# Gather pacing in the first layer of a four-layer graph network: POOL waits for landings instead of marks of VectorE

## The chip, the cores and the metric

One core of one Trainium2 chip runs the whole program. The metric is the device time of one execution in microseconds, the median of several runs. The engines are named as in the profile: PE is TensorE, DVE is VectorE, ACT is ScalarE, POOL is GpSimd, SP is SyncE.

## What is computed

Four graph layers follow one another on 3,125 nodes with 64 features and 100,000 edges sorted by destination; after each layer comes a residual addition and a layer norm. The change touches the first layer alone, a gated attention:

```python
Kh = (x @ Wk.T + bk).reshape(n, H, D)
Vh = (x @ Wv.T + bv).reshape(n, H, D)
Ee = (edge_attr @ We.T + be).reshape(-1, H, D)
score = (Kh[src] * Qh[dst] * (1.0 / np.sqrt(D)) * Ee).sum(-1)
score = jnp.exp(jnp.clip(score, -5.0, 5.0))
msg = Vh[src] * score[..., None]
wV = jax.ops.segment_sum(msg, dst, num_segments=n)
...
x = _layernorm(x + _L0_gnn_ref(...), axis=-1)
```

The rows of K and V that belong to an edge's source, `Kh[src]` and `Vh[src]`, are fetched from a table in device memory by gathers.

## The kernel before

The edges are cut into G = 98 groups of 1,024 edges, eight tiles (C = 8) of 128 edges each. One row of the table `kv_tab` holds a node's key and value, 2 x 64 floats, 512 bytes. One gather (line 634, issued by POOL) fetches 128 such rows, 64 KB, for one tile into the tile `kv` (the trace calls it `shared`); a group has eight gathers. Four slots (RS = 4) hold groups in flight: `kv`, the indices `idx` and the edge features each exist four times.

All engines walk the groups in the same order, each with its own program, with a loop of four groups that is written out slot by slot. They meet at semaphores:

- SP loads a group's indices (line 542, 4 KB) and edge features (line 614, 256 KB) as soon as VectorE has finished the group four before it (`slot_free`).
- POOL (lines 622 to 639) waits for the indices (`idx_in`) and issues the eight gathers. Each adds 16 to the slot's semaphore `kv_in` when it has landed.
- VectorE (lines 687 to 737) waits for all eight gathers and for TensorE's product, multiplies (L704, L712), reduces (L714, L716), forms the messages (L725), adds counts (L698), makes the next group's one-hot rows (L676, L683), and ends a group with the addition to the sums (L736), which frees the slot.
- ScalarE takes the exponential (L780) and prepares the next group (L764, L766, L770, L776); TensorE turns, multiplies and sums (L795 to L852).

VectorE marks two points of each group on the semaphore `half_done`: once at its second product (L712) and once at the messages (line 728). It begins at 3. POOL waits for a mark ahead of the first four gathers of a group and for another ahead of the last four: the first four wait for the messages of the group two before, the last four for the second product of the group before. After each of its waits POOL carries out `pass_on`, an addition to a semaphore that nobody waits for, so the wait stands ahead of the gather and not on it. At the layer's end POOL subtracts the counts of the four `kv_in` again.

In the last layer POOL issues gathers of 264-byte rows (66 floats, line 2265) in fours and waits for all four to land; there the wait is followed by the next gather, with no `pass_on` between:

```python
if j % 4 == 3 or j == tiles_of(i) - 1:

    pool.wait_ge(rows3[s], 16 * (UT * (i // SLOTS) + j + 1))
```

Of the kernel before, what the change touches and what calls it, by code (L numbers as in the profile page):

```python
# [16 lines left out]
C = 8  # L17
# [11 lines left out]
RS = 4  # L29
# [36 lines left out]
def build(nc, x, src, dst, edge_attr_2, edge_attr_64, Wq, bq, Wk, bk, We, be, Wv, bv,  # L66
          attn_w, W_fc, W_attn, W_edge, W_e2n, W_m1, W_m2, out):
    ctx = ExitStack()
    with ctx:
# [9 lines left out]
        def short_sem(name):  # L79


            return nc.alloc_semaphore(name=name)
# [496 lines left out]
        def uses(s):  # L579
# [2 lines left out]

        begun = short_sem("a_begun")
        slot_free, idx_in = short_sem("a_slot_free"), [short_sem(f"a_idx{s}") for s in range(RS)]
        ea_in, kv_in = [short_sem(f"a_ea{s}") for s in range(RS)], [short_sem(f"a_kv{s}") for s in range(RS)]
        hot_ok, ea_t, ea_ts, hot_t, hot_ts = short_sem("a_hot"), short_sem("a_eaT"), short_sem("a_eaTs"), short_sem("a_hotT"), short_sem("a_hotTs")
        ee_ok, qd_ok, sc_ok, ex_ok, msg_ok, sum_ok = (short_sem("a_ee"), short_sem("a_qd"), short_sem("a_score"), short_sem("a_exp"), short_sem("a_msg"), short_sem("a_sum"))
        cleared, q_in = short_sem("a_cleared"), short_sem("a_queries")
        key_ok, lo_ok, count_ok, bank_free = short_sem("a_key"), short_sem("a_lo"), short_sem("a_count"), short_sem("a_count_added")
        count_clear = short_sem("a_count_cleared")  # L590

        half_done = short_sem("a_half_done")
        loop_sems = [begun, slot_free, *idx_in, *ea_in, hot_ok, ea_t, ea_ts, hot_t, hot_ts, ee_ok, qd_ok, sc_ok, ex_ok, msg_ok, sum_ok,
                     cleared, q_in, key_ok, lo_ok, count_ok, bank_free, count_clear, half_done]
        nc.clear_and_free_semaphores(early_sems)
        with nc.Block() as block:
            @block.sync
# [21 lines left out]
            @block.gpsimd  # L619
            def _(pool):  # L620
                nj = sweeps(pool, 1)
                with pool.Fori(0, nj) as j:
                    def gather(g, s, m):

                        pool.wait_ge(half_done, (j * G + g) * 2 + 1)
                        pass_on(pool)
                        pool.wait_ge(idx_in[s], (j * uses(s) + m) * 16)
                        pass_on(pool)
                        for c in range(C):
                            if c == C // 2:  # L630

                                pool.wait_ge(half_done, (j * G + g) * 2 + 2)
                                pass_on(pool)
                            nc.gpsimd.indirect_dma_start(  # L634
                                kv[:, s, c, :], None, kv_tab, bass.IndirectOffsetOnAxis(ap=idx[:, s, c:c + 1], axis=0)
                            ).then_inc(kv_in[s], 16)

                    each(pool, gather)
                    forget_rows(pool, kv_in, slot_free, cleared, (j + 1) * G + RS)

            @block.vector
            def _(dve):
                nj = sweeps(dve, 1)

                dve.sem_inc(slot_free, RS)
                dve.sem_inc(half_done, 3)
                dve.sem_inc(cleared, 1)
                nc.vector.memset(count_i[:, 0:NT * 2 * D], 0)
                nc.vector.memset(msg[:, :, D:D + 1], 1.0)
                nc.vector.memset(qwin[:, :, :, :], 0.0)  # L650
                nc.vector.memset(ones_b[:, :], 1.0)
                rest = be_row[:, :]
                for k in range(BF):
                    nc.vector.tensor_copy(be_part[:, k, :], rest)
                    dve.drain()
                    if k + 1 < BF:
                        nc.vector.tensor_tensor(be_rest[:, k, :], rest, be_part[:, k, :], ALU.subtract)
                        dve.drain()
                        rest = be_rest[:, k, :]
                nc.vector.tensor_scalar(be_rest[:, 0, :], be_part[:, 0, :], ident[0:BF, 0:1], None, ALU.mult)  # L660
                dve.drain()
                for k in range(1, BF):
                    nc.vector.scalar_tensor_tensor(be_rest[:, k % 2, :], be_part[:, k, :], ident[0:BF, k:k + 1], be_rest[:, (k - 1) % 2, :], ALU.mult, ALU.add)
                    dve.drain()
                nc.vector.tensor_copy(be_parts[:, :, :], bc(be_rest[:, (BF - 1) % 2, :], 1, C))
                reset_windows(dve, True)
                dve.sem_inc(bank_free, 2)
                dve.wait_ge(count_clear, 1)
                with dve.Fori(0, nj) as j:
                    dve.wait_ge(cleared, j + 1)  # L670
                    pass_on(dve)
                    start_sweep(dve, begun, True)

                    def node_hots(g, s, m):

                        nc.vector.tensor_tensor(hots[:, s % 2, :, :], bc(dst_rel[:, bass.ds(g, 1), :].rearrange("p g c -> p (g c)"), 2, W),  # L676
                                                bc(iota[:, 0:W], 1, C), ALU.is_equal).then_inc(hot_ok, 1)

                    def key_hots(g, s, m):

                        keys = tile_key[:, bass.ds(g, 1), :].rearrange("p g c -> p (g c)")
                        for c in range(C):
                            last = nc.vector.tensor_scalar(key_hot[:, c, :], iota_key[:, :], keys[:, c:c + 1], None, ALU.is_equal)  # L683
                        last.then_inc(key_ok, 1)

                    def front(g, s, m):
                        node_hots(g, s, m)
                        key_hots(g, s, m)

                    def step(g, s, m, after):  # L690

                        n = j * G + g + 1

                        def add_counts(q):

                            at = count[:, :, bass.ds(group_at[q], WC)]
                            dve.wait_ge(count_ok, j * (G * GG) + g * GG + q + 1)
                            nc.vector.tensor_tensor(at, at, bank[6 + q % 2][:, 0:KC].rearrange("p (h w) -> p h w", w=WC),  # L698
                                                    ALU.add).then_inc(bank_free, 1)

                        kvs = kv[:, s, :, :]
                        dve.wait_ge(kv_in[s], m * (16 * C))
                        dve.wait_ge(ee_ok, n)
                        nc.vector.tensor_tensor(prod[:, :].rearrange("p (c f) -> p c f", c=C),  # L704
                                                bank[3][:, :].rearrange("p (c f) -> p c f", c=C), kvs[:, :, 0:D], ALU.mult)
                        b, *group_at = nc.values_load_multi_w_load_instructions(
                            base_i[0:1, bass.ds(g, 1), 0:1 + GG].rearrange("a g k -> a (g k)"), engines=[mybir.EngineType.DVE],
                            min_val=0, max_val=NP,
                            skip_runtime_bounds_check_because="start_sweep keeps them within 0 and NP")[1]
                        dve.drain()  # L710
                        dve.wait_ge(qd_ok, n)
                        nc.vector.tensor_tensor(prod[:, :], prod[:, :], bank[4][:, :], ALU.mult).then_inc(half_done, 1)  # L712
                        dve.drain()
                        nc.vector.tensor_reduce(score[:, :], prod[:, :].rearrange("p (a d) -> p a d", d=DH), AX.X, ALU.add)  # L714
                        dve.drain()
                        nc.vector.tensor_scalar(score[:, :], score[:, :], -5.0, 5.0, ALU.max, ALU.min).then_inc(sc_ok, 1)  # L716

                        add_counts(0)
                        if after:

                            node_hots(*after)
                        dve.drain()
                        add_counts(1)
                        dve.wait_ge(ex_ok, n)
                        nc.vector.tensor_tensor(msg[:, :, 0:D].rearrange("p c (h d) -> p c h d", h=H),  # L725
                                                kvs[:, :, D:2 * D].rearrange("p c (h d) -> p c h d", h=H),
                                                bc(expo[:, :].rearrange("p (c h) -> p c h", h=H), 3, DH), ALU.mult).then_inc(msg_ok, 1)
                        dve.sem_inc(half_done, 1)
                        for q in range(2, GG):
                            dve.drain()  # L730
                            add_counts(q)
                        if after:

                            key_hots(*after)
                        dve.wait_ge(sum_ok, n)
                        nc.vector.tensor_tensor(acc[0:D + 1, bass.ds(b, W)], acc[0:D + 1, bass.ds(b, W)], bank[5][0:D + 1, 0:W], ALU.add).then_inc(slot_free, 1)  # L736
                        dve.drain()

                    pipelined(dve, front, step)
# [2230 lines left out]
```

## Time and profile before

| | us |
|---|---|
| median of 3 runs | 2118.65 (2118.61 to 2127.87) |
| profiled execution | 2120.02 |
| span of its trace | 2118.2 |
| first layer's gathers, first start to last start | 51.7 to 1061.6 |

Busy time and share of the span: TensorE 1470.2 us (69%), VectorE 1359.5 (64%), POOL 1286.9 (61%), ScalarE 1035.6 (49%). These shares are means over four layers with different limits. The layer in question is the first half of the span; it has to be read by itself, in the rows further down: which engine is ever idle there, and on what.

### The profile page before, as it was taken

To read this page: it belongs to the slowest core of one execution; us is meant where nothing else is said; L and a number is where in the kernel's file an instruction comes from. 1 tells how busy PE (TensorE), PEld (TensorE's weight loads), DVE (VectorE), ACT (ScalarE), POOL (GpSimd) and SP (SyncE) were. 2 spreads that over 40 slices of the span, in tenths; PEclk is the share of its full clock that TensorE was granted. 3 is DMA by queue.
4 is the path that set the end of the run, shared out by engine and by line. 5 is a ranking of instruction groups with operands and counts; after the bars stand their busy time and mean duration, and the time that the engine had idled before them with its cause. 6 is when DMAs were issued, how large, how long until landed. Compare 5 with 4: busy or idle time off the path is not lost. (4 is left out here: it accounts for less than half of the span.)

```text
span 2118.2 us, 45174 instructions
## 1 busy us (share of the span) xinstructions
PE 1470.2 (69%) x13291; PEld 1254.7 (59%) x13291; DVE 1359.5 (64%) x3516; ACT 1035.6 (49%) x2313; POOL 1286.9 (61%) x1384
## 2 busy tenths in 40 slices
PE   3577666767666676676758937856777777777773
PEld 3456555555555555555548817756767666777763
DVE  5777777777777777777778868855544444444433
ACT  3444444445444444544449117824655555555550
POOL 1677777777777777777729104626555555555551
PEclk8788888888888888888869968957877787777775
DMA  6223333333333323233212000041111111111110
GB/s 119 78 80 81 80 79 84 80 80 79 80 80 84 79 79 80 79 83 82 68 52 78 25 2 2 13 128 50 42 42 41 41 43 41 42 42 42 22 22 21
DMA packets 126435, 128.43 MB, mean 61 GB/s; under 512 B 81779, under 2 KB 89127, under 8 KB 126044
## 3 DMA queue, kind: packets, MB, share of 16 engines
q0 software_dynamic: 37824, 64.91, 13.8%
q1 hardware_dynamic: 62934, 54.96, 8.4%
q10 hardware_dynamic: 25542, 6.81, 1.4%
q8 instruction: 80, 1.31, 0.2%
q14 instruction: 55, 0.45, 0.1%
HBM read 116.63 MB, written 9.93 MB: 60 GB/s over the span
## 5 line engine op out<-in xcount | busy, mean ns | idle before, releaser
L634 POOL DMA_INDIRECT shared<-kv_tab,idx x784 | 766.1, 977 | 290.3 <-issue 238.3
L2265 POOL DMA_INDIRECT count<-att_tab,count x302 | 292.1, 967 | 242.1 <-DMA count<-att_tab,count 133.4
L837 PE MATMUL bank<-key_hot,lo_hot 128*128 128x350 f16 x784 | 189.2, 347 | 300.4 <-DVE count L698 234.8
L837 PEld LDWEIGHTS bank<-key_hot,lo_hot 128*128 128x128 f16 x784 | 55.9, 98 | 390.1 <-issue 374.8
L698 DVE TENSOR_TENSOR count<-count,bank 128x350 f32 x392 | 205.2, 524 | 83.0 <-issue 46.0
L770 ACT ACTIVATE lo_dist<-iota_neg,tile_lo 128x128 f16<-128x128 f32 x784 | 238.5, 390 | 0.0
L683 DVE TENSOR_SCALAR key_hot<-iota_key,tile_key 128x350 f16<-128x350 f16 x784 | 196.2, 321 | 0.0
L2624 ACT ACTIVATE shared<-shared 128x128 f32<-128x128 bf16 x384 | 164.9, 484 | 35.2 <-PE bank L2769 29.2
L2769 PEld LDWEIGHTS bank<-shared 128*128 128x128 f32 x768 | 150.6, 253 | 16.7 <-issue 5.7
L704 DVE TENSOR_TENSOR prod<-bank,shared 128x512 f32<-128x512 f32 x98 | 67.7, 691 | 143.8 <-DMA shared<-kv_tab,idx 109.1
L2769 PE MATMUL bank<-shared 128*128 128x150 f32 x768 | 156.9, 362 | 3.8 <-ACT shared L2624 3.7
L852 PE MATMUL bank<-hots,msg 128*65 128x64 f32 x1568 | 155.2, 275 | 0.0
L852 PEld LDWEIGHTS bank<-hots,msg 128*65 128x65 f32 x1568 | 154.6, 191 | 0.4 <-DVE msg L725 0.4
L812 PE MATMUL bank<-webd,eaT 128*128 128x128 f32 x784 | 149.6, 352 | 0.6 <-ACT eaT L764 0.6
L764 ACT ACTIVATE eaT<-bank 128x512 f32<-128x512 f32 x98 | 58.6, 598 | 177.0 <-issue 177.0
L780 ACT ACTIVATE expo<-score 128x32 f32<-128x32 f32 x98 | 22.5, 229 | 245.0 <-DVE score L716 245.0
L812 PEld LDWEIGHTS bank<-webd,eaT 128*128 128x128 f32 x784 | 138.2, 265 | 1.0 <-ACT eaT L764 1.0
L2809 PE MATMUL bank<-count,tab 128*66 128x88 f32 x1200 | 133.3, 290 | 0.0
L2265 POOL DMA_INDIRECT g_edge<-att_tab,count x96 | 90.8, 946 | 69.1 <-DMA g_edge<-att_tab,count 42.1
L2800 PE MATMUL bank<-shared,count 128*68 128x6 f32 x604 | 64.9, 248 | 94.2 <-DVE shared L2466 93.2
L2809 PEld LDWEIGHTS bank<-count,tab 128*66 128x66 f32 x1200 | 129.1, 181 | 0.9
L776 ACT ACTIVATE lo_hot<-lo_dist,small 128x1024 f16<-128x1024 f16 x98 | 112.5, 1148 | 25.5 <-issue 25.4
(523 smaller groups left out, 3098.8 us busy)
## 6 DMA issues: line engine op xcount, KB each, us to landing
shared<-in_edge_attr SPq DMA_DIRECT2D x97, 256.0 KB, 3.1
shared<-kv_tab,idx POOLq DMA_INDIRECT x784
shared<-lo_tab SPq DMA_DIRECT2D x24, 512.0 KB, 3.8
count<-att_tab,count POOLq DMA_INDIRECT x302, 2.4
qwin<-q_tab ACTq DMA_DIRECT2D x196, 16.0 KB
kv_tab<-count SPq DMA_DIRECT2D x1, 1600.0 KB, 10.4
idx<-in_src SPq DMA_DIRECT2D x97, 4.0 KB, 1.5
g_edge<-att_tab,count POOLq DMA_INDIRECT x96, 2.4
```

What stands on the lines that cost most here:

```text
L634: nc.gpsimd.indirect_dma_start(kv[:, s, c, :], None, kv_tab, bass.IndirectOffsetOnAxis(ap=idx[:, s, c:c + 1], axis=0)).then_inc(kv_in[s], 16)
L683: last = nc.vector.tensor_scalar(key_hot[:, c, :], iota_key[:, :], keys[:, c:c + 1], None, ALU.is_equal)
L698: nc.vector.tensor_tensor(at, at, bank[6 + q % 2][:, 0:KC].rearrange("p (h w) -> p h w", w=WC), ALU.add).then_inc(bank_free, 1)
L770: nc.scalar.activation(lo_dist[:, c, :], iota_neg[:, :], ACT.Abs, bias=los[:, c:c + 1])
L776: nc.scalar.activation(lo_hot[:, :, :], lo_dist[:, :, :], ACT.Relu, bias=edge_col, scale=-EDGE).then_inc(lo_ok, 1)
L812: nc.tensor.matmul(bank[3][:, q * P:(q + 1) * P], eaT[:, q * P:(q + 1) * P], webd[:, :], start=q == 0, stop=False, skip_group_check=True)
L837: last = nc.tensor.matmul(bank[6 + q % 2][:, 0:KC], lo_hot[:, c, :], key_hot[:, c, :], start=i == 0, stop=i == GT - 1)
L852: last = nc.tensor.matmul(bank[5][0:D + 1, 0:W], msg[:, c, :], hots[:, s % 2, c, :], start=c == 0, stop=c == C - 1)
L2265: nc.gpsimd.indirect_dma_start(ring[s][:, j, 0:D + 2], None, att_tab[1], bass.IndirectOffsetOnAxis(ap=src_i[:, t:t + 1], axis=0)).then_inc ...
L2624: nc.scalar.activation(low_w[:, n % LOW_RING, :], low_dist[:, n % LOW_RING, :], ACT.Relu, bias=p, scale=minus_p).then_inc(low_ok, 1)
L2769: nc.tensor.matmul(into[:, 0:NT * QW].rearrange("p (h w) -> p h w", w=QW)[:, :, bass.ds(at[j], TW)], low_w[:, n % LOW_RING, :], keys_w[:, ...
L2809: last = nc.tensor.matmul(sum_of[0:D + 2, 0:UW], tab[:, h, 0:D + 2], blocks[:, i % 2, h, :], start=h == 0, stop=h == NT - 1, skip_group_ch ...
```

## The change

POOL no longer waits for marks, and VectorE no longer makes them. A slot's gathers now count on two semaphores: the first three of each four on `kv_first` (96 a group), the fourth of each four on `kv_last` (32 a group). After every fourth gather POOL waits until the three before it have landed, then carries out `pass_on`. VectorE waits for both semaphores where it waited for one. At the layer's end POOL subtracts from eight semaphores instead of four.

```diff
-        half_done = short_sem("a_half_done")
+        STREAK = 4
+        KV_LAST = 16 * C // STREAK
+        KV_FIRST = 16 * C - KV_LAST
...
                     def gather(g, s, m):
 
-                        pool.wait_ge(half_done, (j * G + g) * 2 + 1)
-                        pass_on(pool)
                         pool.wait_ge(idx_in[s], (j * uses(s) + m) * 16)
                         pass_on(pool)
                         for c in range(C):
-                            if c == C // 2:
-
-                                pool.wait_ge(half_done, (j * G + g) * 2 + 2)
-                                pass_on(pool)
                             nc.gpsimd.indirect_dma_start(
                                 kv[:, s, c, :], None, kv_tab, bass.IndirectOffsetOnAxis(ap=idx[:, s, c:c + 1], axis=0)
-                            ).then_inc(kv_in[s], 16)
+                            ).then_inc((kv_last if c % STREAK == STREAK - 1 else kv_first)[s], 16)
+                            if c % STREAK == STREAK - 1:
+
+                                pool.wait_ge(kv_first[s], m * KV_FIRST - 16 * (C - 1 - c) * (STREAK - 1) // STREAK)
+                                pass_on(pool)
 
                     each(pool, gather)
-                    forget_rows(pool, kv_in, slot_free, cleared, (j + 1) * G + RS)
+                    pool.wait_ge(slot_free, (j + 1) * G + RS)
+                    pass_on(pool)
+                    for s in range(RS):
+                        nc.gpsimd.inc_swdge_sem([kv_first[s]], [uses(s) * KV_FIRST], mode="sub")
+                        nc.gpsimd.inc_swdge_sem([kv_last[s]], [uses(s) * KV_LAST], mode="sub")
+                    pool.sem_inc(cleared, 1)
...
-                dve.sem_inc(half_done, 3)
...
-                        dve.wait_ge(kv_in[s], m * (16 * C))
+                        dve.wait_ge(kv_first[s], m * KV_FIRST)
+                        dve.wait_ge(kv_last[s], m * KV_LAST)
...
-                        nc.vector.tensor_tensor(prod[:, :], prod[:, :], bank[4][:, :], ALU.mult).then_inc(half_done, 1)
+                        nc.vector.tensor_tensor(prod[:, :], prod[:, :], bank[4][:, :], ALU.mult)
...
-                        dve.sem_inc(half_done, 1)
```

On POOL, before, the second and third slots of the loop stand as follows (a wait that is named at a row stands ahead of it; ISA and REGISTER_ALU are register work):

```order
L625 ISA
L634 DMA shared<-kv_tab,idx 128x128 [waits a_half_done,a_idx1]
L634 DMA shared<-kv_tab,idx 128x128 x3
L632 REGISTER_ALU
L634 DMA shared<-kv_tab,idx 128x128 [waits a_half_done]
L634 DMA shared<-kv_tab,idx 128x128 x3
L625 ISA
L627 ISA [waits a_half_done]
L634 DMA shared<-kv_tab,idx 128x128 [waits a_idx2]
```

And after the change, the same slots:

```order
L631 DMA shared<-kv_tab,idx 128x128 [waits a_kv_first0,a_idx1]
L631 DMA shared<-kv_tab,idx 128x128 x3
L631 DMA shared<-kv_tab,idx 128x128 [waits a_kv_first1]
L631 DMA shared<-kv_tab,idx 128x128 x3
L628 ISA [waits a_kv_first1]
L631 DMA shared<-kv_tab,idx 128x128 [waits a_idx2]
```

The gathers and their order are the same; each wait for a mark has become a wait for POOL's own three gathers before, and at a group's end it stands ahead of the wait for indices and of the register work.

On VectorE, before, a group's first product (slot 0):

```order
L703 ISA [waits a_kv0]
L704 TENSOR_TENSOR prod<-bank,shared 128x512 [waits a_ee]
L706 ISA
L706 TENSOR_LOAD base_i
L712 TENSOR_TENSOR prod<-prod,bank 128x512 [waits a_qd]
```

And after:

```order
L708 REGISTER_ALU [waits a_kv_first0]
L709 ISA [waits a_kv_last0]
L710 TENSOR_TENSOR prod<-bank,shared 128x512 [waits a_ee]
L712 ISA
L712 TENSOR_LOAD base_i
L718 TENSOR_TENSOR prod<-prod,bank 128x512 [waits a_qd]
```

One wait became two, and no instruction that computes moved.

## Rows read from the trace of the kernel before

**Rows 1.** Costliest lines, 100 to 1040 us: instruction, count | busy us, mean ns | idle before.
```profile
L634 POOL DMA_INDIRECT shared<-kv_tab,idx x736 | 716.8, 974 | 224.2 <-issue 224.2
...
L704 DVE TENSOR_TENSOR prod<-bank,shared 128x512 f32<-128x512 f32 x92 | 63.6, 691 | 134.7 <-DMA shared<-kv_tab,idx 104.2 <-PE bank L814 30.6
```

**Rows 2.** POOL in order of time, and its waits (100 to 1040 us: total, times, longest).
```profile
511.27 0.94 POOL L634 DMA_INDIRECT shared<-kv_tab,idx  x1 [0.30 <-issue]
512.52 0.94 POOL L634 DMA_INDIRECT shared<-kv_tab,idx  x1 [0.30 <-issue]
513.77 0.94 POOL L634 DMA_INDIRECT shared<-kv_tab,idx  x1 [0.30 <-issue]
515.02 0.95 POOL L634 DMA_INDIRECT shared<-kv_tab,idx  x1 [0.30 <-issue]
516.27 1.06 POOL L634 DMA_INDIRECT shared<-kv_tab,idx  x1 [0.30 <-issue]
...
POOL shared L634 <- issue: 224.2, 736, 0.3
```

**Rows 3.** The gather line L634 in the whole trace: durations, idle before, who waited.
```profile
L634 POOL DMA_INDIRECT shared<-kv_tab,idx x784: 940/945/2200, 51.7 to 1061.6; - x196
its engine sat idle before it (us, times) until:
  issue: 238.3, 782
  DMA idx<-in_src: 45.5, 1
  DVE prod L712: 6.5, 1
```

**Rows 4.** In order of time (start, duration): POOL's wait for a mark, layer's start.
```profile
68.03 0.94 POOL L634 DMA_INDIRECT shared<-kv_tab,idx  x1 [0.30 <-issue]
...
74.01 0.69 DVE L712 TENSOR_TENSOR prod<-prod,bank 128x512 f32<-128x512 f32 x1 [1.13 <-PE bank L820]
...
75.48 0.94 POOL L634 DMA_INDIRECT shared<-kv_tab,idx  x1 [6.50 <-DVE prod L712]
```

**Rows 5.** The gather line L2265 of the last layer: idle before, issue to landing.
```profile
its engine sat idle before it (us, times) until:
  DMA count<-att_tab,count: 138.5, 75
...
DMA to landing us min/median/max: 2.3/2.4/4.3
```

**Rows 6.** In order of time: last gather of the first layer, and the layer's end.
```profile
1061.59 1.02 POOL L634 DMA_INDIRECT shared<-kv_tab,idx  x1 [0.30 <-issue]
...
1064.25 0.69 DVE L704 TENSOR_TENSOR prod<-bank,shared 128x512 f32<-128x512 f32 x1 [1.45 <-DMA shared<-kv_tab,idx]
...
1070.74 0.22 DVE L736 TENSOR_TENSOR acc<-acc,bank 65x64 f32 x1 [0.54 <-PE bank L852]
1072.27 0.77 PEld L867 LDWEIGHTS bank<-ident,acc 65*128 65x128 f32 x11 [1.80 <-issue]
```

**Rows 7.** POOL in order of time in the last layer, around one wait.
```profile
1521.12 0.94 POOL L2265 DMA_INDIRECT count<-att_tab,count  x1 [0.30 <-issue]
1522.37 0.94 POOL L2265 DMA_INDIRECT count<-att_tab,count  x1 [0.30 <-issue]
1525.03 0.94 POOL L2265 DMA_INDIRECT count<-att_tab,count  x1 [1.72 <-DMA count<-att_tab,count]
```

**Rows 8.** In order of time: VectorE's last addition of a group and SP's next issue.
```profile
735.02 0.20 DVE L736 TENSOR_TENSOR acc<-acc,bank 65x64 f32 x1
...
735.45 0.33 SPq L542 DMA_DIRECT2D idx<-in_src  x1
```

**Rows 9.** The page's costliest groups: the gather line over the whole span.
```profile
L634 POOL DMA_INDIRECT shared<-kv_tab,idx x784 | 766.1, 977 | 290.3 <-issue 238.3
```

**Rows 10.** The page's DMA issues: count, KB each, median us to landing.
```profile
shared<-in_edge_attr SPq DMA_DIRECT2D x97, 256.0 KB, 3.1
```

More of the change, by code:

```diff
@@ L584, in build @@
         slot_free, idx_in = short_sem("a_slot_free"), [short_sem(f"a_idx{s}") for s in range(RS)]
-        ea_in, kv_in = [short_sem(f"a_ea{s}") for s in range(RS)], [short_sem(f"a_kv{s}") for s in range(RS)]
+        ea_in = [short_sem(f"a_ea{s}") for s in range(RS)]
+        kv_first, kv_last = ([short_sem(f"a_kv_{of}{s}") for s in range(RS)] for of in ("first", "last"))
         hot_ok, ea_t, ea_ts, hot_t, hot_ts = short_sem("a_hot"), short_sem("a_eaT"), short_sem("a_eaTs"), short_sem("a_hotT"), short_sem("a_hotTs")
@@ L590, in build @@
         count_clear = short_sem("a_count_cleared")
-        half_done = short_sem("a_half_done")
+        STREAK = 4
+        KV_LAST = 16 * C // STREAK
+        KV_FIRST = 16 * C - KV_LAST
         loop_sems = [begun, slot_free, *idx_in, *ea_in, hot_ok, ea_t, ea_ts, hot_t, hot_ts, ee_ok, qd_ok, sc_ok, ex_ok, msg_ok, sum_ok,
-                     cleared, q_in, key_ok, lo_ok, count_ok, bank_free, count_clear, half_done]
+                     cleared, q_in, key_ok, lo_ok, count_ok, bank_free, count_clear]
         nc.clear_and_free_semaphores(early_sems)
```

## The prediction

> **What bounds the kernel now.** I read the trace in this order: the costliest lines over the steady part of the first layer, one POOL stretch of that layer, all waits of the gather line, and then three places where a gather or POOL is caught waiting: the layer's start, the layer's end, and the gathers of the last layer.
>
> In the steady part [rows 1] there are 736 gathers, 92 groups of eight, in 716.8 us of busy time and 224.2 us of idle time before them: (716.8 + 224.2) / 92 = 10.23 us a group. The idle time before each gather is 0.30 us and it is put down to "issue", nothing that the trace shows [rows 1, 2]; the longest is 0.3. A gather starts 1.25 us after the one before it, 0.94 + 0.30 [rows 2]. So POOL never waits in the steady part: eight gathers at 1.25 us are 10.0 us and the rest is the lengthening of some gathers (mean 974 ns against 945). VectorE's first product of a group instead sits idle 134.7 us in 92 groups, 1.46 us each, 104.2 of it for the gathers [rows 1]. POOL's issue rate bounds this layer, with the chain through TensorE, ScalarE and VectorE close behind (30.6 us of that idle time ended on TensorE). Whatever keeps POOL from starting a gather lengthens the layer one for one; whatever helps VectorE alone brings nothing.
>
> **The change, part by part.**
>
> *The marks that go.* POOL now waits for two marks of VectorE in a group. Over the whole layer 782 of 784 gathers have only the 0.30 us ahead of them; one waits for its indices, and one waits 6.50 us for a mark, at the start [rows 3, 4]. What is removed is therefore worth 6.50 - 0.30 = 6.2 us, once. VectorE's additions to the marks stand beside its work and it has idle time, so taking them away gives nothing.
>
> *The wait that comes.* After the fourth gather of each four POOL waits until the third has landed. Queued behind that wait on POOL are the next gathers; VectorE's product of the next group waits for those. No row of this layer shows POOL in such a wait, so it is built from three pieces. Count from the start of the third gather. Without a wait, the fourth starts at 1.25 and the next one at 2.50 [rows 2].
>
> First piece, the landing. The gathers of the last layer (264 bytes a row) land 2.3 / 2.4 / 4.3 us (min, median, max) after their issue [rows 5]. In the first layer (512 bytes a row) the last gather of all starts at 1061.59 and VectorE, which waits for it, starts at 1064.25 [rows 6]: 2.66 us, less 0.08 because this gather took 1.02 instead of 0.94, is 2.58, with VectorE's own reaction in it. So the landing lies between 2.40 and 2.58; I take the middle, 2.49. (The Trainium skill, page "DMA: Bandwidth & Descriptors", section "Anatomy of one DMA — SWDGE (gpsimd) path", gives a fixed 2.0 us plus bytes over 436 GB/s; worked out for 64 KB that is an estimate of 2.15 us, and by it the term of this wait below would be 84 us instead of 150. The rows of the last layer, 2.4 us for half the bytes, speak against it.)
>
> Second piece, POOL's reaction. In the last layer the wait stands on the gather itself: the fourth of a four starts at 1522.37 and the next at 1525.03 [rows 7], 2.66 us, of which 2.40 are the landing, so 0.26 from landing to start. In the first layer a wait is followed by an addition to a semaphore (`pass_on`), and only then comes the gather. The one place where POOL is caught in that form is the mark at the start: VectorE's product ends at 74.01 + 0.69 = 74.70, the gather starts at 75.48 [rows 4], 0.78 us. The changed wait has this form, with `pass_on` behind it, so I take 0.78; 0.26 is the other end.
>
> Together the next gather starts at 2.49 + 0.78 = 3.27 instead of 2.50: 0.77 us more a four. The ends are 2.40 + 0.26 - 2.50 = 0.16 and 2.58 + 0.78 - 2.50 = 0.86. There are 196 fours and 195 of them are followed by another gather: 195 x 0.77 = **150 us**.
>
> *The work behind the wait at a group's end.* There a second wait (for the indices), a second `pass_on` and register work stand between the landing and the next gather. Today they run ahead while gathers are queued; behind a wait that really waits they are exposed. No row shows them on POOL; the nearest is SP's, where a wait, its `pass_on` and register work separate the end of VectorE's last addition, 735.22, from SP's issue at 735.45 [rows 8]: 0.23 us. I take 0.23 for each of 97 group ends, **22 us**, with 0 (still run ahead) and 0.46 (a loop's edge as well) as ends: 0 to 45 us.
>
> *Smaller terms.* Gathers beside certain VectorE work are longer: mean 977 against a median of 945 [rows 3, 9], 784 x 0.032 = 25 us in all. A lengthened fourth gather no longer delays anything, because the landing of the third decides; a quarter of 25 is **6 us less** (ends 0 and 25 less). The start gives **6.2 us** back. At the layer's end POOL subtracts from eight semaphores instead of four, before the barrier: VectorE's last addition ends at 1070.96 and TensorE goes on at 1072.27 [rows 6], so four more cost at most 1.3 us; I take **0.6**.
>
> *What hides and what is late next.* The wait of VectorE on two semaphores instead of one costs nothing, since VectorE idles there anyway. POOL can now run up to four groups ahead, as far as indices are loaded; being slower than the chain that uses its rows, it won't. The chain's own period is at most today's 10.23, so it stays covered under a POOL period of 10.23 + 2 x 0.77 + 0.23 - 0.06 = 11.94 us. The other layers have no changed instruction.
>
> *Sum.* 150 + 22 - 6 - 6 + 1 = 161 us. The profiled execution took 2120.0 us (span 2118.2), 1.4 above the median of the runs, 2118.65. So 2120.0 + 161 - 1.4 = 2279.6, rounded **2279 us**, 7.6% slower. The forecast's own ends: landing 2.40 or 2.58 is 195 x 0.09 = 18 either way; register work 22 less or 23 more; lengthening 19 less or 6 more: 2220 to 2326.
>
> **The rivals.**
>
> *Short reaction.* If the gather behind the `pass_on` is taken as quickly as in the last layer, 0.26 instead of 0.78, a four costs 2.49 + 0.26 - 2.50 = 0.25, 49 us in all; with the other terms kept, 49 + 22 - 6 - 6 + 1 = 60, and the time is 2178. For it: the same operation on the same engine shows 0.26. Against: the 6.50 us wait shows 0.78 in the form that the change uses. (The Trainium skill, page "Perfetto Trace Analysis", section "DMA Instruction — SWDGE (GPSIMD)", says that a gather is put into a wait queue before its semaphores are satisfied, which is this rival as long as the gather itself carries the wait; [rows 7] agree with it, [rows 4] do not show it.)
>
> *Hidden wait, not slower.* If the third gather has landed before POOL would take up the next one, the wait costs nothing and the 6.2 us of the start remain: 2118.65 - 6.2 = 2112, or no change if run-ahead of POOL brings nothing at the start either. It decides at a landing of 2.50 - 0.26 = 2.24 us with the short reaction, 1.72 with the long one. The shortest landing in the last layer is 2.3 [rows 5], at the smaller size, so this needs both pieces to be outside what is seen.
>
> *Edge loads beside the third gather.* SP loads 256 KB of edge features per group, 3.1 us to landing [rows 10]. If that load falls on the third gather of a four, its landing goes towards the 4.3 us maximum [rows 5]: at most 1.9 us more, once a group; half of it, 0.95 x 98 = 93, gives 2372. Against: the load is issued once a group, 0.23 us and one index load after VectorE's last addition [rows 8], at a fixed place of the period, and only two of the eight gathers, the third and the seventh, are waited for last.
>
> **How the numbers follow.** Forecast 0.80, short reaction 0.10, hidden wait 0.03, edge loads 0.07. The forecast's ends hold nearly all of its 0.80, so the range has to reach down to the short reaction; that leaves out the two last cases: 2170 to 2330. What a measurement of this kernel can tell from no change is about 0.5%, 10.6 us. Only the hidden wait is not slower than that: faster by over 0.5% 0.01, within 0.5% 0.03, slower 0.96.
>
> **What the changed profile would show.** Gathers of the layer still at a median of 945 ns; the fifth of each group starting 1.07 us after the end of the fourth instead of 0.30, put down to the gathers' landing; the first of a group about 1.3 us after the last of the one before; some 195 such waits; no 6.50 us wait at the start; a period near 11.9 us; VectorE's first product idle for about 3 us a group, nearly always for gathers and no longer for TensorE. The forecast is wrong if the idle time before the fifth gather is near 0.5 (short reaction), if it stays at 0.30 (hidden), or if it is well over 1.1 with landings over 3 us (edge loads), or if the gathers themselves change length.

## The result and the profile after

The changed kernel takes 2292.44 us (median of 10 runs, 2287.85 to 2299.47) against 2118.63 before (10 runs): ratio 1.082, 95% interval 1.0797 to 1.0843. The forecast was 2279, its own ends 2220 to 2326.

The profiled execution took 2294.5 us, its span is 2292.7: 174.5 more than before. The first view is the page's costliest groups, the rows of the gather and of VectorE's first product (count | busy us, mean ns | idle before); they answer [rows 1, 9]. VectorE's product now sits idle 324.4 / 98 = 3.31 us a group, nearly all of it for gathers; forecast about 3.

```profile
L631 POOL DMA_INDIRECT shared<-kv_tab,idx x784 | 768.1, 980 | 466.8 <-issue 232.6
...
L710 DVE TENSOR_TENSOR prod<-bank,shared 128x512 f32<-128x512 f32 x98 | 67.7, 691 | 324.4 <-DMA shared<-kv_tab,idx 320.3
```

The gathers are as long as they were, 768.1 us in all against 766.1. What grew is the idle time ahead of them. The next view is the gather line by itself (answers [rows 3, 5]): duration, first and last start, then its idle time by what ended it (us, times), then issue to landing.

```profile
L631 POOL DMA_INDIRECT shared<-kv_tab,idx x784: 938/944/2196, 58.2 to 1240.1; - x196
its engine sat idle before it (us, times) until:
  issue: 232.6, 619
  DMA shared<-kv_tab,idx: 182.2, 164
  DMA idx<-in_src: 52.0, 1
...
DMA to landing us min/median/max: 2.4/2.5/2.9
```

The wait for a mark at the start (6.5 us in [rows 3]) is gone; waits for POOL's own gathers stand in its place. The row `issue` holds waits too: 619 times 0.305 would be 188.8 us, not 232.6. By the idle times themselves 203 gathers have more than 0.31 us ahead of them: the 195 that follow a wait, and eight others. From the first gather's start to the last one's the layer now takes 1240.1 - 58.2 = 1181.9 us, before 1061.6 - 51.7 = 1009.9: **172.0 us more**. The rest of the 174.5 is no larger than what varies among the kernels below anyway: the first gather waits 6.5 us longer for its indices (52.0 against 45.5; among the kernels anything between 44.5 and 52.1), and the part behind the last gather's start is 4.0 us shorter (1052.6 against 1056.6; among the kernels 1050.0 to 1060.8).

Those 172 us can be read off one line each. Without waits 783 gathers would have 0.305 us ahead of them, 238.8 in all; they have 232.6 + 182.2 = 414.8, so 176.0 more. Plus 2.0 of longer gathers, less the 6.2 of the start, is 171.8.

POOL in order of time (start, duration; in brackets the idle time and what ended it) shows one period of the layer; [rows 2] is the same view before.

```profile
602.42 0.94 POOL L631 DMA_INDIRECT shared<-kv_tab,idx  x1 [1.20 <-DMA shared<-kv_tab,idx]
603.67 0.94 POOL L631 DMA_INDIRECT shared<-kv_tab,idx  x1 [0.30 <-issue]
604.92 0.94 POOL L631 DMA_INDIRECT shared<-kv_tab,idx  x1 [0.30 <-issue]
606.16 0.94 POOL L631 DMA_INDIRECT shared<-kv_tab,idx  x1 [0.30 <-issue]
608.07 1.12 POOL L631 DMA_INDIRECT shared<-kv_tab,idx  x1 [0.96 <-DMA shared<-kv_tab,idx]
609.50 0.94 POOL L631 DMA_INDIRECT shared<-kv_tab,idx  x1 [0.30 <-issue]
610.75 1.02 POOL L631 DMA_INDIRECT shared<-kv_tab,idx  x1 [0.30 <-issue]
612.07 0.94 POOL L631 DMA_INDIRECT shared<-kv_tab,idx  x1 [0.30 <-issue]
614.33 0.94 POOL L631 DMA_INDIRECT shared<-kv_tab,idx  x1 [1.31 <-DMA shared<-kv_tab,idx]
```

This group takes 614.33 - 602.42 = 11.91 us, forecast 11.94. The fifth gather has 0.96 us ahead of it, the first of the next group 1.31; over all groups the means are 0.99 and 1.31. The mean period, 1181.9 x 8 / 783 = 12.08, is longer than the one shown: it has the edge of POOL's loop of four groups and the eight long idle times of the last section in it.

### The profile page after: what moved, and what is told of

It reads as the page before. It is cut to its first block and busy times, and to the rows that moved or that the text cites. A ratio compares the mean times of both kernels' runs of the same rounds, so it can differ in the third digit from the quotient of the medians.

```text
span 2292.7 us, 45005 instructions
## 1 busy us (share of the span) xinstructions
PE 1539.6 (67%) x13291; PEld 1321.1 (58%) x13291; DVE 1354.3 (59%) x3516; ACT 1035.5 (45%) x2313; POOL 1288.9 (56%) x1384
## 3 DMA queue, kind: packets, MB, share of 16 engines
q8 instruction: 80, 1.31, 0.2%
## 5 line engine op out<-in xcount | busy, mean ns | idle before, releaser
L631 POOL DMA_INDIRECT shared<-kv_tab,idx x784 | 768.1, 980 | 466.8 <-issue 232.6
L842 PE MATMUL bank<-key_hot,lo_hot 128*128 128x350 f16 x784 | 203.7, 369 | 399.4 <-DVE count L703 368.1
L710 DVE TENSOR_TENSOR prod<-bank,shared 128x512 f32<-128x512 f32 x98 | 67.7, 691 | 324.4 <-DMA shared<-kv_tab,idx 320.3
L688 DVE TENSOR_SCALAR key_hot<-iota_key,tile_key 128x350 f16<-128x350 f16 x784 | 190.9, 315 | 0.0
L857 PEld LDWEIGHTS bank<-hots,msg 128*65 128x65 f32 x1568 | 186.7, 224 | 0.4 <-DVE msg L731 0.4
L857 PE MATMUL bank<-hots,msg 128*65 128x64 f32 x1568 | 184.6, 308 | 0.0
L817 PE MATMUL bank<-webd,eaT 128*128 128x128 f32 x784 | 160.0, 369 | 0.6 <-ACT eaT L769 0.6
L817 PEld LDWEIGHTS bank<-webd,eaT 128*128 128x128 f32 x784 | 147.4, 280 | 1.0 <-ACT eaT L769 1.0
L2814 PE MATMUL bank<-count,tab 128*66 128x88 f32 x1200 | 128.7, 283 | 0.0
L2814 PEld LDWEIGHTS bank<-count,tab 128*66 128x66 f32 x1200 | 124.5, 175 | 0.9
L2805 PEld LDWEIGHTS bank<-shared,count 128*68 128x68 f32 x604 | 64.9, 217 | 103.9 <-issue 103.9
```

The lines of the kernel that those rows point to most:

```text
L631: nc.gpsimd.indirect_dma_start(kv[:, s, c, :], None, kv_tab, bass.IndirectOffsetOnAxis(ap=idx[:, s, c:c + 1], axis=0)).then_inc((kv_last i ...
L817: nc.tensor.matmul(bank[3][:, q * P:(q + 1) * P], eaT[:, q * P:(q + 1) * P], webd[:, :], start=q == 0, stop=False, skip_group_check=True)
L842: last = nc.tensor.matmul(bank[6 + q % 2][:, 0:KC], lo_hot[:, c, :], key_hot[:, c, :], start=i == 0, stop=i == GT - 1)
L857: last = nc.tensor.matmul(bank[5][0:D + 1, 0:W], msg[:, c, :], hots[:, s % 2, c, :], start=c == 0, stop=c == C - 1)
L2805: last = nc.tensor.matmul(sum_of[0:D + 4, bass.ds(at[t], TW)], ring[j % SLOTS][:, t, :], dh_p[:, j % PS, t, :], start=False, stop=t == til ...
L2814: last = nc.tensor.matmul(sum_of[0:D + 2, 0:UW], tab[:, h, 0:D + 2], blocks[:, i % 2, h, :], start=h == 0, stop=h == NT - 1, skip_group_ch ...
```

## The experiments

They ask whether the price is what the prediction made it: a landing and POOL's reaction, that is the time from the landing to the next gather's start, which end later than the next gather would have started anyway. The rivals are a short reaction, a fixed price of any wait on a landing, and run-ahead of POOL that would hurt without any wait.

### No waits at all

```diff
-                            if c % STREAK == STREAK - 1:
-
-                                pool.wait_ge(kv_first[s], m * KV_FIRST - 16 * (C - 1 - c) * (STREAK - 1) // STREAK)
-                                pass_on(pool)
```

> Neither marks nor landing waits: POOL waits for indices alone, VectorE waits as in the changed kernel. Theory (POOL was at its own pace before, the marks held it up once, at the start): 2112, 6 us under the kernel before, every gather but the first with 0.30 us ahead of it. Rival (POOL, up to four groups ahead, has too many gathers under way and slows, or the marks kept something in step): gathers longer than 945 ns at the median or gaps that come back, 2119 or more.

Measured: 2108.08 us, 0.9962 of the kernel before (0.9942 to 0.9981). The gather line, idle time by what ended it:

```profile
L631 POOL DMA_INDIRECT shared<-kv_tab,idx x784: 940/945/2202, 51.2 to 1056.2; - x196
its engine sat idle before it (us, times) until:
  issue: 238.6, 783
  DMA idx<-in_src: 45.0, 1
```

All 783 gathers behind the first have 0.30 us ahead of them, and at the median they are as long as before (945 ns). First to last start is 1005.0 us, 4.9 under the kernel before. The marks had cost the one wait at the start and nothing else, and nothing that they kept in check shows up without them. This is the fastest of all the kernels here.

### Waiting for two, three or four of each four, and for seven of eight

The counts alone are changed: the gathers that count on `kv_first`, and how many of them are waited for.

```diff
-        KV_LAST = 16 * C // STREAK
+        KV_LAST = 16 * C // 2
...
-                            ).then_inc((kv_last if c % STREAK == STREAK - 1 else kv_first)[s], 16)
+                            ).then_inc((kv_last if c % STREAK >= 2 else kv_first)[s], 16)
...
-                                pool.wait_ge(kv_first[s], m * KV_FIRST - 16 * (C - 1 - c) * (STREAK - 1) // STREAK)
+                                pool.wait_ge(kv_first[s], m * KV_FIRST - 16 * (C - 1 - c) * 2 // STREAK)
```

> POOL waits for the first two of each four instead of the first three; all else as changed. Theory (the price is the landing of the third, 2.49 us after its start, plus POOL's reaction of 0.78): the second lands 1.25 us earlier, so POOL could take up the next gather at 1.24 + 0.78 = 2.02 us after the third's start, before the 2.50 at which it would start anyway. The idle time ahead of a gather goes back to 0.30 and the time to the kernel before less the 6.2 us of the start: 2112, at most 2119. Rival (a wait on landings has a price of its own, wherever it stands): most of the 172 us stays, over 2200.

Measured: 2121.02 us, 1.0019 of the kernel before (1.0001 to 1.0036). The idle time by what ended it:

```profile
L631 POOL DMA_INDIRECT shared<-kv_tab,idx x784: 938/944/2200, 50.6 to 1065.1; - x196
its engine sat idle before it (us, times) until:
  issue: 219.9, 678
  DMA idx<-in_src: 44.5, 1
  DMA shared<-kv_tab,idx: 32.0, 105
```

The fixed price is ruled out: the same 196 waits cost 219.9 + 32.0 - 238.8 = 13.1 us where they cost 176.0 when one gather more is waited for. But the wait isn't quite free, as it was expected to be: 2112, at most 2119, was forecast. The 105 that are put down to landings have no more than the usual 0.305 us ahead of them (32.0 / 105). The excess stands in the row `issue`: 54 gathers right behind a wait, nearly all of them a group's fifth, have up to 0.6 us (together 5 us), and eight single ones have 1.1 to 1.6 (more on these at the end; together 8 us). Waiting for one more instead:

```diff
-        KV_LAST = 16 * C // STREAK
+        KV_LAST = 0
...
-                            ).then_inc((kv_last if c % STREAK == STREAK - 1 else kv_first)[s], 16)
+                            ).then_inc(kv_first[s], 16)
...
-                                pool.wait_ge(kv_first[s], m * KV_FIRST - 16 * (C - 1 - c) * (STREAK - 1) // STREAK)
+                                pool.wait_ge(kv_first[s], m * KV_FIRST - 16 * (C - 1 - c))
...
-                        nc.gpsimd.inc_swdge_sem([kv_last[s]], [uses(s) * KV_LAST], mode="sub")
...
-                        dve.wait_ge(kv_last[s], m * KV_LAST)
```

> POOL waits for all four of each four instead of the first three. Theory: what is waited for starts 1.25 us later and lands 1.25 us later, so each of the 195 waits costs 1.25 us more: 0.99 us of idle time ahead of a group's fifth gather become 2.24, and the time 2292 + 244 = 2536. Rival (the wait's price is mostly fixed): under 2400.

Measured: 2544.46 us (one run, expected 2536). POOL in order of time, around a group's fifth gather and the next group's first:

```profile
600.91 1.07 POOL L631 DMA_INDIRECT shared<-kv_tab,idx  x1 [0.30 <-issue]
604.23 1.06 POOL L631 DMA_INDIRECT shared<-kv_tab,idx  x1 [2.25 <-DMA shared<-kv_tab,idx]
...
608.10 0.95 POOL L631 DMA_INDIRECT shared<-kv_tab,idx  x1 [0.30 <-issue]
611.58 0.94 POOL L631 DMA_INDIRECT shared<-kv_tab,idx  x1 [2.53 <-DMA shared<-kv_tab,idx]
```

One gather later costs about 1.25 us more, as the theory says: 2.25 ahead of this fifth gather and 2.29 on the mean, expected 2.24. And one wait instead of two in a group:

```diff
-        STREAK = 4
+        STREAK = 8
```

> One wait per group, for the first seven of eight, instead of two. Theory: the wait ahead of the fifth gather goes, 98 x (0.99 - 0.30) = 67 us, the one at the group's end stays at about 1.3: 2292 - 67 = 2225. Rival (fewer waits let more gathers pile up, and their landing takes longer): the gain is under 40 us, idle time at the group's end well over 1.4.

Measured: 2217.84 us (one run), expected 2225. The costliest lines of POOL, the gather's row:

```profile
L631 POOL DMA_INDIRECT shared<-kv_tab,idx x784 | 769.9, 982 | 388.4 <-issue 257.5 <-DMA shared<-kv_tab,idx 86.3 <-DMA idx<-in_src 44.5
```

257.5 + 86.3 = 343.8 us of idle time behind the first gather, 71.0 less than in the changed kernel; the 67 of the wait ahead of the fifth gather are in it. The wait that is left costs what it did: from the seventh gather's start to the next group's first are 3.46 us at the median, in the changed kernel 3.50. So the rival's later landings did not come.

### The form of the wait

To put the wait on the gather itself, POOL's loop of four groups was written out over all 98, so that the counts are constants. First that alone:

```diff
-                    each(pool, gather)
+                    for g in range(G):
+                        gather(g, g % RS, g // RS + 1)
```

> The changed kernel with POOL's loop of four groups written out over all 98, so that the landing waits are on constants and no loop edge stands behind them. Theory (register work and the loop's edge behind a wait are exposed): the idle time at the loop's edge, 1.57 us, falls to the 1.16 of the other group ends, 24 x 0.4 = 10 us: 2282. Rival (that work still runs ahead): no change, 2292.

Measured: 2297.30 us, 1.0808 of the kernel before (1.0782 to 1.0835), which can't be told from the 1.082 of the changed kernel; the expected 10 us didn't come. The gather's row of POOL's costliest lines:

```profile
L631 POOL DMA_INDIRECT shared<-kv_tab,idx x784 | 774.3, 988 | 457.8 <-DMA shared<-kv_tab,idx 212.5 <-issue 199.7 <-DMA idx<-in_src 45.5
```

The idle time at the loop's edge did fall, from a median of 1.57 to 1.25 us, 24 times, 7.5 us. But all idle time behind the first gather is 412.2 against 414.8, so 5 us came back ahead of other gathers, and the gathers themselves are 774.3 us against 768.1. Why these are longer was not tried. Then the same with the wait on the gather:

```diff
                         pool.wait_ge(idx_in[s], (j * uses(s) + m) * 16)
                         pass_on(pool)
+                        if g > 0:
+                            pool.wait_ge(kv_first[(g - 1) % RS], ((g - 1) // RS + 1) * KV_FIRST)
                         for c in range(C):
+                            if c == STREAK:
+                                pool.wait_ge(kv_first[s], m * KV_FIRST - KV_FIRST // 2)
...
-                            if c % STREAK == STREAK - 1:
-
-                                pool.wait_ge(kv_first[s], m * KV_FIRST - 16 * (C - 1 - c) * (STREAK - 1) // STREAK)
-                                pass_on(pool)
```

> As the one before (loop written out, constants), with the landing wait standing on the gather itself: no addition to a semaphore behind it, and the wait for indices ahead of it. What is waited for is the same. Theory (POOL's reaction is 0.78 us because the gather behind the addition has yet to be taken up by the engine's sequencer; with the wait on the gather it is 0.26): idle time ahead of every fourth gather 0.55 instead of 0.99 and about 1.2, 195 x 0.25 = 49 us over the kernel before less 6: 2162. Rival (the reaction belongs to landings of gathers, not to the form of the wait): as the one before, about 2282.

Measured: 2150.27 us, 1.0112 of the kernel before (1.0087 to 1.0136), 147 us under the one with `pass_on`. Idle time of the gather line, and POOL in order of time:

```profile
  issue: 180.0, 589
  DMA shared<-kv_tab,idx: 104.0, 194
...
602.34 0.94 POOL L635 DMA_INDIRECT shared<-kv_tab,idx  x1 [0.30 <-issue]
603.78 0.94 POOL L635 DMA_INDIRECT shared<-kv_tab,idx  x1 [0.50 <-DMA shared<-kv_tab,idx]
...
607.52 1.02 POOL L635 DMA_INDIRECT shared<-kv_tab,idx  x1 [0.30 <-issue]
608.95 0.94 POOL L635 DMA_INDIRECT shared<-kv_tab,idx  x1 [0.41 <-DMA shared<-kv_tab,idx]
```

The same landings are waited for, and each of the 194 leaves 104.0 / 194 = 0.54 us ahead of the next gather, expected 0.55, instead of 0.99 and 1.31. That costs 194 x (0.54 - 0.30) = 45 us: the landing with a short reaction. From the first gather's start to the last one's the two kernels differ by 152 us. 52 of them lie at the waits ahead of the fifth gather, where only `pass_on` is gone; 71 at the group ends, where the wait for indices has also moved ahead; 10 are the eight long idle times, which don't occur here; 18 are shorter gathers between the waits. Shorter gathers (750.5 us in all, less than in any other kernel here with 128 rows) are also why the time is 12 us under the expected 2162; what made them shorter is not shown.

The two reactions of the prediction, 0.26 and 0.78, are both real, and the form of the wait decides between them. The traces have the landing on record for a part of the gathers. Behind a wait with `pass_on` the fifth gather starts 0.77 us after the landing (0.770 to 0.786 in 148 waits of four kernels: the changed one, the written-out loop, the one with all four waited for and the one with half the rows). In the last layer of the kernel before, where the wait stands on the gather, it is 0.26 (0.257 to 0.259 in 99 waits). What POOL does in the half microsecond between the two, the profile doesn't show.

### Half the rows

This kernel is the written-out loop with `pass_on`; from the fifth group on each gather fetches only 64 of the 128 rows, so it leaves half of those rows out.

```diff
+                        R = P if g < RS else P // 2
                         for c in range(C):
                             nc.gpsimd.indirect_dma_start(
-                                kv[:, s, c, :], None, kv_tab, bass.IndirectOffsetOnAxis(ap=idx[:, s, c:c + 1], axis=0)
+                                kv[0:R, s, c, :], None, kv_tab, bass.IndirectOffsetOnAxis(ap=idx[0:R, s, c:c + 1], axis=0)
```

> The loop written out over all groups, landing waits followed by the addition as changed; from the fifth group on each gather fetches 64 rows instead of 128, so the output is not the reference's. It asks two things of a side finding: in the changed kernel every 88th gather, the second of its group, has 1.67 us ahead of it instead of 0.30, put down to nothing, eight times in the layer. If that is counted in rows (or descriptors), the spacing doubles to 176 gathers and four remain; if it is counted in gathers, eight remain. And the price of the wait: if a landing of 64 rows comes sooner, the idle time ahead of a group's fifth gather, 0.99 to 1.03, falls by as much; a gather's own 0.94 us should fall if it is paid by row and stay if it is paid by gather.

Measured: 2234.98 us (one run). The gather line:

```profile
L632 POOL DMA_INDIRECT shared<-kv_tab,idx x784: 892/903/2194, 50.9 to 1174.5; - x196
...
DMA to landing us min/median/max: 2.3/2.4/4.2
```

Half the rows take 0.04 us off a gather's 0.94 and 0.1 off its landing, at the median; the idle time ahead of the fifth gather is 0.97 on the mean against 1.03 with 128 rows. So pace and price of the wait are paid mostly by the gather and little by the row. All in all the kernel is 62 us shorter than the written-out loop with 128 rows: 38 in the gathers themselves (736.2 us), 24 in the idle time ahead of them. None of the eight idle times of 1.67 us remains, neither four nor eight.

## Why the prediction was right, step by step

- **POOL's pace bounds the layer.** Right. Taking all waits away brings 8 us (0.9962), and every gather then stands 0.30 us behind the one before it. Each kernel's time follows its idle time ahead of gathers: 239 us at 2108, 252 at 2121, 344 at 2218, 415 at 2292, 659 at 2544.
- **The marks are worth 6.2 us, once.** Right: first to last start is 4.9 us shorter without them.
- **The landing, 2.49 us** (2.40 to 2.58). Right: the profile after gives 2.5 at the median, 2.4 to 2.9 (the 150 gathers that have a landing on record). The estimate of 2.15 that the prediction worked out from the page "DMA: Bandwidth & Descriptors" of the Trainium skill (section "Anatomy of one DMA — SWDGE (gpsimd) path"), and set aside, is below the shortest, 2.4.
- **The reaction, 0.78 us.** Right: 0.77 (0.770 to 0.772) in each of the 25 groups with a landing on record. The group shown above is one of them: its third gather, started at 604.92, has landed after 2.38, at 607.30, and the fifth starts at 608.07. The prediction had it from a single event, the mark at the start [rows 4].
- **Work behind the wait at a group's end, 0.23 us.** Right: in the 24 groups with a landing on record the next group's first gather starts 0.99 us after it, 0.22 more than 0.77. That a row of SP, another engine, gave POOL's figure is luck. At the loop's edge, which has no landing on record, it is about 0.4 more: on the mean 3.89 us from the seventh gather's start to the next group's first, 3.46 to 3.53 at the other group ends.
- **Lengthened gathers, 6 us less.** Too small. Without lengthening two gathers take 2 x (0.944 + 0.305) = 2.50 us. Before, first to last start is 25.7 us over that pace and the 6.2 of the start. Now 12.5 are left in the stretches between the waits (first to third and fifth to seventh gather of a group), so 13.2 us went. As durations the gathers are no shorter (2.0 us longer in all): a lengthened gather ahead of a wait takes up a part of the wait.
- **The layer's end, 0.6 us.** Right: from VectorE's last addition to TensorE's next instruction are 1.94 us instead of 1.31; without any wait, but with the same eight subtractions, 1.95.
- **The sum.** From the third gather's start to the fifth's are now 3.26 us on the mean, from the seventh's to the next group's first 3.59, instead of 2.50: 74.9 + 105.7 = 180.6 us, forecast 172. With the other terms 180.6 - 13.2 - 6.2 + 10.9 (the eight idle times below) = 172.1, what was measured; the forecast's sum without the layer's end was 160.
- **What was missing.** Eight idle times of 1.67 us, 8 x 1.37 = 10.9 us. The loop's edge (24 x 0.4, some 9 us, which only the forecast's upper end held) and the lengthened gathers (7 us) were missed too, but in opposite directions; that they cancel is luck. With the eight idle times in it the forecast would have been within 3 us of 2292.
- **The rivals.** The short reaction is not what this change does, but what the same landings cost with the wait on the gather: 45 us there, where the prediction had 49. (Its 2178 also held 22 us of work behind the wait, which in that kernel stands ahead of it; 2150 was measured.) The hidden wait nearly holds where one gather less is waited for (2121). Edge loads reached few of the third gathers, if any: the landings on record end at 2.9 us, and only 3 of the 98 stretches from the third gather's start to the fifth's are over 3.6 us.

## What to carry to other kernels

POOL bounds this layer. Two waits a group cost it nothing as long as they passed early enough (782 of 784 gathers before had only 0.30 us ahead of them); with the landing one gather later they cost the whole way from the event to the next instruction's start, less the time at which that would have started anyway. So compare three times before placing one: when the event comes, how long the engine takes to go on behind it, and when the next instruction would have started anyway. Where a wait has to stand close, put it on the waiting instruction itself and put other waits and register work ahead of it; here that took 147 us off (2297 to 2150), some 124 of them at the waits.

## What was not expected of the hardware

In the changed kernel eight gathers have 1.67 us ahead of them that the trace puts down to nothing. POOL in order of time around the first of them:

```profile
228.21 0.94 POOL L631 DMA_INDIRECT shared<-kv_tab,idx  x1 [1.32 <-DMA shared<-kv_tab,idx]
230.82 0.95 POOL L631 DMA_INDIRECT shared<-kv_tab,idx  x1 [1.67 <-issue]
232.08 0.94 POOL L631 DMA_INDIRECT shared<-kv_tab,idx  x1 [0.30 <-issue]
```

It is always the second gather of a group, from the 114th gather on every 88th, that is every eleventh group. The written-out loop and the wait for seven of eight have the same eight; with all four waited for there are seven of 1.86 us, 96 apart; with two of four they are 1.1 to 1.6. The kernel before, the kernel without waits and the one with the wait on the gather have none. So far it shows only with a landing wait and `pass_on`; that it needs POOL to have just run out of queued gathers was not shown. With 64 rows a gather they are gone. That fits neither of the counts that this kernel was to tell apart: eight would have stayed if gathers were counted, four if rows were. What it is stays open. Its price here is 11 of 172 us.
